# Joining self- and cross-attention of a decoder layer into one block of programs

### What is the reference?

```python
def _layernorm(x, axis=-1, eps=1e-05):
    m = jnp.mean(x, axis=axis, keepdims=True)
    v = jnp.var(x, axis=axis, keepdims=True)
    return (x - m) / jnp.sqrt(v + eps)
...
    def _L0_attn_ref(x, w_q, w_k, w_v, w_o):
...
        q, k, v = (proj(w_q), proj(w_k), proj(w_v))
        scores = jnp.einsum('bhqd,bhkd->bhqk', q, k) / jnp.sqrt(jnp.float32(D_K))
        attn = jax.nn.softmax(scores, axis=-1)
        out = jnp.einsum('bhqk,bhkd->bhqd', attn, v)
        out = out.transpose(0, 2, 1, 3).reshape(B, S, HIDDEN)
        return jnp.einsum('bse,oe->bso', out, w_o)
...
    def _L0_xattn_ref(query, key, value, position_ids, src_mask, Wq, Wk, Wv, Wo):
...
        q = q * cos + _rotate_half(q) * sin
        k = k * cos + _rotate_half(k) * sin
        k = jnp.repeat(k, GROUPS, axis=1)
        v = jnp.repeat(v, GROUPS, axis=1)
        scores = jnp.einsum('bhqd,bhkd->bhqk', q, k) / jnp.sqrt(jnp.float32(D))
        mask = src_mask[:, None]
        scores = jnp.where(mask == 0, jnp.float32(-1000000000.0), scores)
        attn = jax.nn.softmax(scores, axis=-1)
        x = jnp.einsum('bhqk,bhkd->bhqd', attn, v)
        x = x.transpose(0, 2, 1, 3).reshape(nb, q_len, H * D)
        return x @ Wo
...
    x = x + _L0_attn_ref(_layernorm(x, axis=-1), L0_attn_w_q, L0_attn_w_k, L0_attn_w_v, L0_attn_w_o)
    x = x + _L0_xattn_ref(_layernorm(x, axis=-1), ctx_4096, ctx_4096, pos_BxS2, mask_BxSxS2_ik0, L0_xattn_Wq, L0_xattn_Wk, L0_xattn_Wv, L0_xattn_Wo)
    x = x + _L0_ffn_ref(_layernorm(x, axis=-1), L0_ffn_gate, L0_ffn_kernel, L0_ffn_bias, L0_ffn_lora_A, L0_ffn_lora_B, L0_ffn_lora_A_shared, L0_ffn_lora_B_shared)
    return x
```

### What does the change do?

Both attentions run in one block, one program per engine; cross-attention is a class whose engine parts are called from self-attention's programs. Its buffers are placed by hand over those of self-attention, and waits on self-attention's semaphores (`prior`) guard them. Its norm is made in four parts of four tiles. ScalarE normalises a tile as x * rstd + offset, where VectorE has made the offset (`fold`). The first eight tiles are turned, and the first block's queries projected, among self-attention's last two iterations; the other eight tiles are turned among the queries of the second block. The loads of weights, tables and mask wait for the last reader of what lay in their place. The loop from iteration 0 of cross-attention on keeps its order.

```diff
 
-    def finish_vector(self, nc, dve, part=0):
+    def gather_vector(self, nc, dve, part=0):
 
         tiles, first = self.parts[part], self.var_base + self.before(part)
         cols = slice(tiles[0], tiles[-1] + 1)
@@ -136,9 +136,16 @@
             nc.vector.bn_aggr(self.mv[:, t, :], self.stats[:, t, :]).then_inc(self.var, 1)
         dve.wait_ge(self.var, first + len(tiles))
         nc.vector.tensor_scalar(self.sd[:, cols], self.mv[:, cols, 1], EPS, None, ALU.add).then_inc(self.var, 1)
+
+    def invert_vector(self, nc, dve, part=0):
+        cols = slice(self.parts[part][0], self.parts[part][-1] + 1)
         dve.wait_ge(self.root, self.root_base + part + 1)
         nc.vector.reciprocal(self.rstd[:, cols], self.sd[:, cols]).then_inc(self.norm, 1)
         dve.wait_ge(self.norm, self.root_base + part + 1)
+
+    def finish_vector(self, nc, dve, part=0):
+        self.gather_vector(nc, dve, part)
+        self.invert_vector(nc, dve, part)
 
...
+        cross = CrossAttention(nc, Memory(nc, stack, "p4_"), base, ([ps_s[:, 2 + i, :] for i in range(2)], [ps_s[:, 0, :], ps_s[:, 1, :], ps_o, ps_t[0]],
+                               ps_qk, ps_t[1]), prior, x, norm2, norm3, ident, cross_drams, linear_drams)
...
-            for it in range(1, ITS + 2):
-                if it < ITS:
-                    scores(it)
-                if it + 1 < ITS:
-                    project("k", it + 1)
+            for it in range(1, ITS - 1):
+                scores(it)
+                project("k", it + 1)
                 if it > 1:
                     output(it - 2, 0)
                     output(it - 2, 1)
-                if it <= ITS:
-                    turn(it - 1)
-                if it + 1 < ITS:
-                    project("q", it + 1)
+                turn(it - 1)
+                project("q", it + 1)
                 if it > 1:
                     output(it - 2, 2)
                     output(it - 2, 3)
-                if it <= ITS:
-                    mix(it - 1)
+                mix(it - 1)
+            cross_tile, cross_queries, rest = cross.tensor(pe)
+            scores(ITS - 1)
+            output(ITS - 3, 0)
+            output(ITS - 3, 1)
+            turn(ITS - 2)
+            output(ITS - 3, 2)
+            output(ITS - 3, 3)
+            mix(ITS - 2)
+            cross_tile(0)
+            cross_tile(1)
+            output(ITS - 2, 0)
+            output(ITS - 2, 1)
+            cross_tile(2)
+            cross_tile(3)
+            turn(ITS - 1)
+            output(ITS - 2, 2)
+            output(ITS - 2, 3)
+            cross_queries(0, 0)
+            mix(ITS - 1)
+            cross_queries(0, 1)
+            output(ITS - 1, 0)
+            output(ITS - 1, 1)
+            cross_tile(4)
+            cross_tile(5)
+            cross_queries(0, 2)
+            cross_tile(6)
+            cross_tile(7)
+            output(ITS - 1, 2)
+            output(ITS - 1, 3)
+            cross_queries(0, 3)
+            rest()
...
+            cross_normalise, cross_hi, cross_weights, cross_loads, rest = cross.scalar(act)
+            outputs_hi(ITS - 3)
+            norm2.finish_scalar(nc, act, 0)
+            move_values(ITS - 1)
+            exponentials(ITS - 1, 0)
+            for u in range(3):
+                copy_turned(ITS - 2, u)
+            exponentials(ITS - 1, 1)
+            copy_turned(ITS - 2, 3)
+            cross_weights(0, 0)
+            cross_weights(0, 1)
+            cross_normalise(0)
+            cross_normalise(1)
+            outputs_hi(ITS - 2)
+            cross_hi(0)
+            cross_normalise(2)
+            cross_hi(1)
+            cross_normalise(3)
+            norm2.finish_scalar(nc, act, 1)
+            cross_hi(2)
+            cross_hi(3)
+            cross_normalise(4)
+            cross_normalise(5)
+            for u in range(PARTS):
+                copy_turned(ITS - 1, u)
+            cross_weights(0, 2)
+            cross_weights(0, 3)
+            cross_loads()
+            outputs_hi(ITS - 1)
+            norm2.finish_scalar(nc, act, 2)
+            cross_hi(4)
+            cross_normalise(6)
+            cross_hi(5)
+            cross_normalise(7)
+            cross_hi(6)
+            cross_normalise(8)
+            cross_hi(7)
+            cross_normalise(9)
+            norm2.finish_scalar(nc, act, 3)
+            rest()
...
+            cross_fold, cross_lo, cross_mask, cross_rotate, rest = cross.vector(dve)
+            add(ITS - 4, 1)
+            norm2.gather_vector(nc, dve, 0)
+            outputs_lo(ITS - 3)
+            shift(ITS - 1, 0)
+            cross_fold(0)
+            shift(ITS - 1, 1)
+            add(ITS - 3, 0)
+            invert(ITS - 1, 0)
+            invert(ITS - 1, 1)
+            add(ITS - 3, 1)
+            norm2.gather_vector(nc, dve, 1)
+            outputs_lo(ITS - 2)
+            cross_lo(0)
+            cross_lo(1)
+            cross_fold(1)
+            add(ITS - 2, 0)
+            cross_lo(2)
+            cross_lo(3)
+            cross_mask()
+            add(ITS - 2, 1)
+            norm2.gather_vector(nc, dve, 2)
+            cross_rotate(0, 0)
+            outputs_lo(ITS - 1)
+            cross_fold(2)
+            cross_rotate(0, 1)
+            add(ITS - 1, 0)
+            cross_lo(4)
+            cross_lo(5)
+            cross_rotate(0, 2)
+            cross_lo(6)
+            cross_lo(7)
             add(ITS - 1, 1)
+            norm2.gather_vector(nc, dve, 3)
+            cross_rotate(0, 3)
+            cross_fold(3)
+            rest()
...
-def cross_attention(nc, stack_type, x, norm2, norm3, bound, ident, mask_dram, cos_scr, sin_scr, wq_dram, wo_dram, k_scr, v_scr, linear_drams):
-
-    with stack_type() as stack:
-        m = Memory(nc, stack, "p4_")
+                place_values(it + 1)
+            cross_weights, rest = cross.gpsimd(pool)
+            cross_weights(0, 0)
+            cross_weights(0, 1)
+            for u in range(PARTS):
+                normalise_p(ITS - 1, u)
+            cross_weights(0, 2)
+            cross_weights(0, 3)
+            rest()
...
+        def tile_bank(t):
+
+            return ps_s[t % 2] if t < 2 * TPB else ps_o[1 + 2 * (t % 2)]
...
-            load_q(0, 0)
-            load_q(0, 1)
+            need(sp, prior["q_done"], PRIOR_ITS)
+            need(sp, prior["k_done"], PRIOR_ITS)
+            for h in range(H):
+                load_q(0, h)
+            need(sp, prior["v_placed"], PRIOR_ITS)
+            need(sp, prior["v_moved"], PRIOR_ITS)
             sp.dma_start(cos_t[:, :], cos_scr).then_inc(tables_in, 16)
             sp.dma_start(sin_t[:, :], sin_scr).then_inc(tables_in, 16)
-            load_q(0, 2)
-            load_q(0, 3)
+            need(sp, prior["s_done"], PRIOR_ITS)
             for r in range(2):
                 sp.dma_start(bound[r * SEQ:(r + 1) * SEQ, :, :].bitcast(I32), mask_dram).then_inc(mask_in, 16)
             for g in range(KVH):
@@ -1011,6 +1138,9 @@
...
                 need(pe, all_lo, t - 1)
-                transpose_chunks(nc, ps_t[t % 2], xn[t % 2], ident).then_inc(transposed, 1)
-
-            for t in range(TPB):
-                turn_tile(t)
-            need(pe, all_lo, TPB)
-            for h in range(H):
-                queries(0, h, lambda c: turn_tile((h + 1) * TPB + c) if h + 1 < NB else None)
-            need(pe, all_lo, TILES)
-            queries(1, 0)
-            scores(0)
-            for h in range(1, H):
-                queries(1, h)
-            turn(0, 0)
-            turn(0, 1)
-            for it in range(LAST - 1):
-                mix(it, 0)
...
+                if t == 0:
+                    need(pe, prior["s_shifted"], PRIOR_ITS * 2)
+                if t == 2 * TPB:
+                    need(pe, prior["y_added"], PRIOR_ITS * 2)
+                transpose_chunks(nc, tile_bank(t), xn[t % 2], ident).then_inc(transposed, 1)
+
+            def rest():
+                queries(1, 0)
+                scores(0)
+                queries(1, 1)
+                for t in range(2 * TPB, 3 * TPB):
+                    turn_tile(t)
+                queries(1, 2)
+                for t in range(3 * TPB, TILES):
+                    turn_tile(t)
+                queries(1, 3)
+                turn(0, 0)
...
-            load_keys(0)
-            load_values(0)
-            norm2.finish_scalar(nc, act)
-            for b, weights in enumerate(((0, 1), (2, 3), (), ())):
-                for h in weights:
-                    split_q_hi(act, 0, h)
-                for t in range(b * TPB, (b + 1) * TPB):
-                    need(act, transposed, t + 1)
-                    nc.scalar.activation(xt_hi[:, :, t * P:(t + 1) * P], ps_t[t % 2].rearrange("p (c n) -> p c n", c=KC),
-                                         ACT.Copy).then_inc(all_hi, 1)
-            for h in range(H):
-                split_o_hi(act, 0, h)
-            values_hi(0)
...
+            def normalise_tile(t):
+                need(act, folded, t // TPB + 1)
```

(215 more changed lines are left out.)

388 lines of the change are left out of this document (159 added, 229 removed).

### Where does the old version spend its time?

One profiled execution on the slowest core, in us unless ns is written; L12 is line 12 of the kernel. 1 busy time (PEld: TensorE's weight loads), 2 busy tenths in 40 slices (PEclk: granted clock), 3 DMA queues, 4 the chain that ended last, 5 costly groups with the idle time before them and its releaser, 6 DMA issues.

```text
span 1466.2 us, 27911 instructions
## 1 busy us (share of the span) xinstructions
PE 1403.5 (96%) x11616; PEld 1160.9 (79%) x11616; DVE 1029.9 (70%) x1472; ACT 417.2 (28%) x710; POOL 520.8 (36%) x459
## 2 busy tenths in 40 slices
PE   7999999999995679999999999999999999999999
PEld 6788888788884568888888888888888888878787
DVE  3655553788887677777777776777877777778754
ACT  4211233655662321222222222222122122122321
POOL 4322220434431244344344344244344344342221
PEclk9999999999998789999999999999999999999999
DMA  8564320000000411111111011111011011003011
GB/s 246 187 194 165 115 87 1 16 10 17 10 2 28 131 44 37 37 50 39 30 58 30 29 58 37 32 49 44 30 44 44 29 44 44 30 15 106 7 58 58
DMA packets 79115, 84.08 MB, mean 57 GB/s; under 512 B 9824, under 2 KB 50928, under 8 KB 78736
## 3 DMA queue, kind: packets, MB, share of 16 engines
q1 hardware_dynamic: 68976, 63.42, 13.8%
q10 hardware_dynamic: 9216, 16.78, 3.5%
q0 software_dynamic: 800, 2.11, 0.5%
HBM read 59.22 MB, written 23.07 MB: 56 GB/s over the span
## 4 chain that ended last, share of the span: by engine, by line
PE 57%; DVE 6%; issue 2%; ACT 2%; POOL 1%; DMA 0%; ACTq 0%; SPq 0%; DVEq 0%
PE p_ps_q L75 4%; PE p_ps_q L77 4%; PE p_ps_q L76 4%; PE p_ps_s L1057 4%; PE p_ps_o L1097 4%; PE p_ps_o L1095 4%; PE p_ps_o L1096 4%; PE p_ps_y L1095 3%; PE p_ps_y L1096 3%; PE p_ps_y L1097 3%; PE p_ps_o L75 3%; PE p_ps_o L76 3%; PE p_ps_o L77 3%; PE p_ps_o L1082 3%; PE p_ps_s L1068 2%
## 5 line engine op out<-in xcount | busy, mean ns | idle before, releaser
L1416 POOL TENSOR_TENSOR p_q_rot<-p_q_rot,p_rb 128x512 f32<-128x512 f32 x128 | 166.4, 1300 | 346.5 <-DVE p_rb L164 346.5
L1195 ACT ACTIVATE p_o_hi<-p_ps_o 128x512 fp32r<-128x512 f32 x128 | 66.9, 601 | 244.3 <-PE p_ps_o L1082 244.3
L893 POOL TENSOR_TENSOR p_pn<-p_p,p_inv 128x512 f32<-128x512 f32 x64 | 66.2, 1065 | 162.5 <-DVE p_inv L817 159.9
L75 PE MATMUL p_ps_q<-p_xt_hi,p_wq_hi 128*128 128x512 f32 x256 | 108.5, 424 | 0.1
L1301 DVE TENSOR_TENSOR p_o_lo<-p_ps_o,p_o_hi 128x512 fp32r<-128x512 f32 x128 | 80.2, 684 | 38.2 <-ACT p_o_hi L1195 37.9
L1189 ACT ACTIVATE p_pt_hi<-p_ps_s 128x512 fp32r<-128x512 f32 x64 | 38.2, 599 | 238.1 <-PE p_ps_s L1068 238.0
L75 PE MATMUL p_ps_o<-p_xt_hi,p_wq_hi 128*128 128x512 f32 x256 | 103.8, 405 | 0.0
L77 PE MATMUL p_ps_q<-p_xt_hi,p_wq_lo 128*128 128x512 f32 x256 | 101.5, 396 | 0.0
L1095 PE MATMUL p_ps_y<-p_wo_hi,p_o_hi 128*128 128x512 f32 x256 | 100.2, 392 | 1.3 <-DVE p_o_lo L1301 1.3
L76 PE MATMUL p_ps_q<-p_xt_lo,p_wq_hi 128*128 128x512 f32 x256 | 100.7, 393 | 0.0
L76 PE MATMUL p_ps_o<-p_xt_lo,p_wq_hi 128*128 128x512 f32 x256 | 100.5, 392 | 0.0
(11 more groups left out here) (234 smaller groups left out, 3662.5 us busy)
## 6 DMA issues: line engine op xcount, KB each, us to landing
v_scratch<-p_v_out SPq DMA_DIRECT2D x32, 256.0 KB
k_scratch<-p_k_out SPq DMA_DIRECT2D x32, 256.0 KB, 2.1
p_raw<-in_wq SPq DMA_DIRECT2D x32, 256.0 KB, 3.1
p_k_t<-k_scratch ACTq DMA_DIRECT2D x32, 256.0 KB, 2.7
p_v_in<-v_scratch ACTq DMA_DIRECT2D x32, 256.0 KB, 2.9
p_raw<-in_wo SPq DMA_DIRECT2D x32, 256.0 KB, 2.6
x_sb<-in_x SPq DMA_DIRECT2D x16, 256.0 KB, 3.0
out<-p_y SPq DMA_DIRECT2D x16, 256.0 KB, 2.0
```

The lines of the kernel that those rows point to most:

```text
L75: nc.tensor.matmul(out, lh, rh, start=(c == 0), stop=False)
L893: nc.gpsimd.tensor_tensor(pn[:, u * PB:(u + 1) * PB, :, :].rearrange("p b j k -> p j b k"), part, scale.unsqueeze(3).broadcast_to([P, HALF ...
L1195: nc.scalar.activation(o_hi[:, half * UT:(half + 1) * UT, :, r, :], ps_o[2 * half + r][:, :].rearrange("p (t h q) -> p t h q", t=UT, h=H), ...
L1416: nc.gpsimd.tensor_tensor(q_rot[:, h, :], q_rot[:, h, :], rb[:, :], ALU.add).then_inc(q_added, 1)
```

### How fast was the old version?

| | us |
|---|---|
| median of three runs | 1466.87 |
| the profiled execution | 1468.24 |
| its span | 1466.2 |
| TensorE busy | 1403.5 (96%) |
| VectorE busy | 1029.9 (70%) |
| GpSimd busy | 520.8 (36%) |
| ScalarE busy | 417.2 (28%) |

### What was predicted before the run?

The prediction took VectorE to bound the hand-over: 71.2 less 8 plus 3 is 66 us of work, with 12 us of waits 78 in place of 100, so 1466.9 - 22 = 1445 us, 8 times in 10 between 1435 and 1456.

### Faster or slower?

Change in run time: -1.8%.

| | before | after |
|---|---|---|
| median of the timed runs, us | 1467.96 (4 runs) | 1441.66 (4 runs) |
| span of the profiled execution, us | 1466.2 | 1438.7 |
| TensorE busy, us | 1403.5 | 1397.2 |
| VectorE busy, us | 1029.9 | 1023.3 |
| ScalarE busy, us | 417.2 | 429.9 |

The ratio after to before is 0.9822, with a 95% interval of 0.9805 to 0.9839: 26.3 us less. The profile's slices of after show the dip at the hand-over (slices 12 to 14, counted from 0) much shallower, and the low clock beside it gone at this resolution.

The account below looks back on a forecast made before the run.

Parts of the forecast that it names:

- VectorE's work after the change: At the hand-over: 71.2 us of VectorE work, less 8 plus 3, is 66 us if it never waited.
- 12 us of waits: At the hand-over: VectorE's estimated waits for turned rotations, queries, tiles turned two at a time, mask and tables.
- the 100 us from 440 to 540: The hand-over's length before the change, forecast to become 78 us, a gain of 22 us.
- the removed idle time: At the hand-over: VectorE's idle time that the change would take away, 17 us.
- Who paces the stretch: At the hand-over: VectorE, busy 71.2 of 100 us, sets the length, not TensorE, busy 61.4 us.
- The moved normalisations: At the hand-over: sixteen normalisations, about 0.5 us each, go to ScalarE, 8 us less for VectorE.
- the extra norm steps: At the hand-over: three more rounds of small norm steps, estimated at 1 us each, added to VectorE.
- The block boundary: Between self- and cross-attention: nothing of the latter starts before the last tile's statistics; 6.3 us of TensorE's 17.9 us wait.
- The waits that were feared: At the hand-over: VectorE waits for GpSimd's turned rotations and for late mask and table loads, among 12 us of waits.
- All of it reaches the end: Outside the hand-over: nothing before or behind changes its order, so the whole gain of 22 us reaches the end.
- The other side: Last self-attention iterations: in-order queues wait for cross-attention work put ahead, costing more than the gaps; 1473 us, slower 0.04.

### Why was the prediction right, and which terms were off?

The hand-over is the stretch from the additions of self-attention's last three iterations to the second iteration of cross-attention: 440.1 to 545.0 us before, 440.4 to 517.7 after. The prediction was 1445 us, in a range of 1435 to 1456; 1441.7 was measured.

- **The main cause of the 26.3 us** (1467.96 to 1441.66) is that VectorE's idle time in the hand-over fell from 31.2 to 10.5 us, because cross-attention's first tiles and queries run between the last steps of self-attention. With all of the change kept but that order undone, the kernel took 1459.3 us, VectorE's idle time was 29.0 us and its work nearly the same, and the hand-over was 17.6 us longer. Without the moved normalisations the same order is worth 13.9 us.
- **The lengths.** The prediction summed VectorE's work after the change (66 us) and 12 us of waits to a new hand-over of 78 us. Measured: 66.8 and 10.5, 77.3 us. It took the old one as the 100 us from 440 to 540, but it ran on to 545 and was 104.9 us long. That term was mis-sized, and it is 4.9 of the 5.6 us by which the gain in the hand-over came out larger than forecast (27.6 against 22). For the same reason the removed idle time, its largest term, was 20.7 us and not 17.
- **Who paces the stretch.** The prediction took VectorE, not TensorE, as what sets the length of the hand-over, although the largest waits in the profile were TensorE's. Shown: with 8.7 us of work given back to VectorE in the changed kernel, the hand-over grew by 10.7 us. Shown for one part: with TensorE's clock raised to 0.97 from 0.64 in the kernel before, the time from the first tile's normalisation to the tenth tile's turn was 21.7 us against 21.0. For the rest of the hand-over the clock was not raised, and what it contributes stays open. VectorE does not pace it alone: the chain that ended last, followed back through the changed hand-over, adds up to 31.8 us on VectorE, 22.2 on TensorE and 8.5 on GpSimd.
- **The moved normalisations.** The prediction took 8 us off VectorE and put 3 us on for the extra norm steps, 5 us net. Both were too small, and it is luck that the errors cancel: the sixteen normalisations were 9.6 us of VectorE in the kernel before, and the small steps of the norm grew from 1.6 to 5.9 us, as they come four times and with an offset; the net is 5.3 us. VectorE's work fell by 6.9 us in all, for instance because making the mask limits took 2.4 us instead of 3.4. With the sixteen back on VectorE the kernel took 1453.0 us, and the hand-over 88.0 us instead of 77.3.
- **The block boundary.** The prediction named as part of the loss that nothing of cross-attention could begin before the last tile's statistics and the join. Removing the join alone gained little: with one block and early loads only, in the old order, the kernel took 1468.4 us, 0.9988 of the kernel before, and the hand-over 105.0 us against 104.9. VectorE's idle time did fall by 4.7 us there, but its work rose by 4.8, since its normalisations ran beside GpSimd and took 13.5 us instead of 9.6.
- **The waits that were feared.** Mask and tables, loaded once their places were free, were never waited for: the mask's two loads were issued from 443.0 on and landed 9.8 and 11.4 us later, and its limits were made at 461.8. The turned rotations on GpSimd cost TensorE one wait of 2.2 us.
- **All of it reaches the end.** From cross-attention's second iteration to the last instruction it is 921.2 us before and 921.0 after.
- **The other side,** a slower kernel of 1473 us because in-order queues hold up self-attention's last softmax, did not come. ScalarE and GpSimd had cross-attention's weight splits ahead of the last softmax's steps, and VectorE was busy 19.05 of the 20 us from 440 to 460.

### What carries over to other kernels?

Where two phases meet, measure the engine with the most work in the meeting stretch, and split its time into work and idle; the largest waits can belong to another engine, as TensorE's did here. If that engine's idle time comes from the chain of one phase, put the other phase's independent steps between its links; removing the join alone gained nothing in the stretch here, and with all preparation moved early as well 3 us. Work taken off that engine paid here about in full, with little idle time (10.7 us for 8.7 us) and with much (7.0 us for 7.8 us). Count what each instruction lasts beside its neighbours and not alone: the same sixteen normalisations took between 9.6 and 13.5 us.

### What did the runs show of the hardware?

**VectorE beside GpSimd.** A normalisation of 128x512 took 0.54 us on VectorE, but 1.59 us at 494.13 in the kernel before, where GpSimd's addition ran from 494.18 for 1.26 us. It can also be GpSimd that is held: at 503.70 in the same kernel VectorE made the first of the mask limits in 1.23 us, and GpSimd's addition, started at 503.75, took 2.30 us. With the normalisations back on VectorE, making the mask limits from 128x2048 took 2.31 us beside a GpSimd subtraction, against 1.22 in the changed kernel. The clearest place is in the changed kernel, where a product of 128x4 values ends with GpSimd's addition:

```profile
485.33 1.26 POOL L1583 TENSOR_TENSOR p_q_rot<-p_q_rot,p_rb 128x512 f32<-128x512 f32 x1 [5.10 <-DVE p_rb L171]
```

```profile
485.36 0.17 DVE L143 RECIPROCAL rstd<-sd 128x4 f32<-128x4 f32 x1
485.56 1.05 DVE L1484 TENSOR_TENSOR p_offset<-p_offset,rstd 128x4 f32<-128x4 f32 x1
```

The product ends at 486.61 and the addition at 486.59; at 444.16 the same product took 0.16 us. The Trainium skill, "SBUF — State Buffer", section "SBUF: two separate sides", says that the two engines share a pair of ports as an exclusive lock, for VectorE instructions in a two-port mode or with two inputs in SBUF, and that whoever comes second waits for the whole instruction. This trace agrees for the product (started 0.23 us behind GpSimd, held to its end) and for GpSimd's addition of 2.30 us (started 0.05 us behind VectorE). It does not for the normalisation at 494.13, which is recorded 0.05 us ahead of GpSimd and was the one lengthened; there the measurement decides. ScalarE's normalisations, 0.80 to 0.81 us each, show no such lengthening; VectorE's subtractions and rotations that read PSUM stayed at 0.63 to 0.69 us.

**Changing ScalarE's function.** To take another function ScalarE loads a table. The change adds two such loads, and one of them stands between two of its instructions:

```profile
455.52 0.81 ACT L1344 ACTIVATE p_xn<-x_sb,p_offset,rstd 128x512 f32<-128x512 f32 x1
456.35 1.28 ACT L153 ACT_TABLE_LOAD   x1
457.64 0.20 ACT L153 ACTIVATE sd<-sd 128x4 f32<-128x4 f32 x1
```

From the end of the normalisation (456.33) to the start of the root (457.64) it is 1.31 us. The Trainium skill, "ScalarE: Activation LUTs", section "What ACT_TABLE_LOAD costs", gives 1283 ns for the load and 1380 ns more for a drain, 2.66 us in all. The load agrees (1.28 us); the drain is not seen here, and the measurement decides.
